# Attentions over 128 keys: fill and row minimum in one VectorE operation per head, query parities in one eviction, values and copies in other places

## The chip, the cores and the metric

The kernel is one program that runs on all 8 cores of one Trainium2 chip, each core with its own batch element; no core waits for another. The metric is the device time of the slowest core in microseconds, and the profile shows the slowest of the eight.

## What is computed

Four layers follow one another on a (128, 256) activation per core: a non-local block, an instance-normalised attention, a decoder block, and a recurrent block. The change lies in the third, whose two attentions have 16 heads of 16 channels, 128 queries and 128 keys:

```python
def attention(q, k, v, mask):
    scores = jnp.einsum('bhqd,bhkd->bhqk', q, k) / jnp.sqrt(jnp.float32(HD))
    scores = scores * mask - 10000.0 * (1.0 - mask)
    probs = jax.nn.softmax(scores, axis=-1)
    return jnp.einsum('bhqk,bhkd->bhqd', probs, v)
ln_out = layernorm(hidden_states, ln1_s, ln1_b)
q, k, v = jnp.split(ln_out @ w_qkv + b_qkv, 3, axis=-1)
x = hidden_states + merge_heads(attention(...q, k, v, ltor_mask)) @ w_ao + b_ao
ln_out = layernorm(x, ln2_s, ln2_b)
q = ln_out @ w_q + b_q
k, v = jnp.split(encoder_states @ w_kv + b_kv, 2, axis=-1)
x = x + merge_heads(attention(...q, k, v, cross_mask)) @ w_co + b_co
```

A third layer norm and a two-layer network with gelu close that block.

## The kernel before, in words

Everything is fp32 and written by hand: one instruction stream per engine, in the order in which it is to run, with semaphores between the streams (a wait on a semaphore stands in the engine's own stream, so all that is behind it in that stream waits too). SyncE starts all loads at the beginning and stores the result at the end. There is no planner; the order of the code is the order of the work.

An attention (`attention(a)`, a = 0 for self, 1 for cross, once in each engine's stream) treats the heads in four groups of four, k = 0 to 3. The steps, with the lines of the kernel before:

- TensorE projects the normalised rows to queries in two halves (L1229, `of_queries`) and, in the self attention, to keys (L1236) and values (L1016 through `project_rows`, called at L1270). The keys and values of the cross attention are made earlier, from the encoder's rows.
- A group's scores are four matmuls of 32 rows each (L1263), two heads to 32 rows. So that one of the two heads falls out, each half of the queries is stored twice, with the rows of the other parity zeroed: VectorE does this for the first half (L788), ScalarE for the second (L540).
- VectorE reads a group's scores from PSUM, scales and multiplies by the mask (`masked`, L797, 128x512). The fill, -10000 where the mask is 0, is added by VectorE for groups 0 and 3 (`filled`, L803) and by GpSimd for groups 1 and 2 (`fills`, L412). VectorE takes the negated row maximum of a group (`maxima`, L809).
- ScalarE takes the exponential head by head, with the row's sum accumulated (L550): sixteen operations, each followed by one that writes the sum out.
- TensorE transposes the four heads of a group (L1306), and VectorE copies them from PSUM (`copied`, L827; the last group half by VectorE, L847, half by ScalarE, L557). Then the transposed weights are multiplied with the values (`context`, L1281, four matmuls per group).
- The row sums' reciprocals (L838, L845) are spread over the head's 16 channels (L839, L554), transposed (`sums_turned`, L1287), copied (L849, L559) and multiplied onto the result (VectorE's `context`, L833). The output projection follows (L1320); it adds onto the residual, which an identity matmul has put there (L1299).

The self attention's values get their bias on VectorE (`values`, L733), straight from PSUM, behind the last row maximum; those of the cross attention on GpSimd (L423). GpSimd's stream is: residual plus bias (L417), cross values, `fills(0)`, `fills(1)`, then a wait for the late loads (L429), four operations that prepare a weight for the fourth layer (L431, L432, twice each), and the fourth layer's products.

`keep_warm(n, bank)` (L1019, L1022) issues n matmuls on a tile of zeros, whose result nobody reads, where TensorE would otherwise stand still.

Of the kernel before, what the change touches and what calls it, by code (L numbers as in the profile page):

```python
# [89 lines left out]
def four_layers(nc, first, cols, rows, kv_mask, bits, enc, masks, wh, wo, w_ff1, w_ff2, w3, maa_w1, maa_w2, td_w1, td_w2,  # L90
                sel, gather, out):
    with ExitStack() as stack:
# [44 lines left out]
        def rv(name):  # L137
# [36 lines left out]
        VE = sb("VE", [P, N])  # L174
        MN = sb("MN", [P, 2, 128])
# [92 lines left out]
        qe_mm, qt_dve, qt_act, ke_mm, kt_dve, kt_ready, ve_mm, v2_ready, fill_ready = (  # L268
            sem(s) for s in ("qe_mm", "qt_dve", "qt_act", "ke_mm", "kt_dve", "kt_ready", "ve_mm", "v2_ready", "fill_ready"))
        sc_mm, sc_masked, sc_filled, sc_nmax, sc_exp, p_tr, p_out, p_out_act = (  # L270
            sem(s) for s in ("sc_mm", "sc_masked", "sc_filled", "sc_nmax", "sc_exp", "p_tr", "p_out", "p_out_act"))
# [91 lines left out]
        def _(pool):  # L363
# [14 lines left out]
            g.tensor_copy(IDENT_B[:, :], IDENT[:, :]).then_inc(ident_b_ready, 1)  # L378

# [27 lines left out]
            def fills(a):  # L407

                for k in POOL_FILLS:
                    pool.wait_ge(sc_masked, 4 * a + k + 1)  # L410
                    hs = slice(4 * k, 4 * k + 4)
                    g.tensor_tensor(SM[:, a, hs, :], SM[:, a, hs, :], FILL[:, a, :].unsqueeze(1).to_broadcast([P, 4, C]),  # L412
                                    ALU.add).then_inc(sc_filled, 1)
# [6 lines left out]
            for par in range(2):  # L420
                pair_of = lambda x: x.rearrange("p (h r d) -> p h r d", r=2, d=D2)[:, :, par, :]
                to = V2[:, 1, :, par * D2:(par + 1) * D2].rearrange("p (h r) d -> p h r d", r=2)[:, :, par, :]
                last = g.tensor_tensor(to, pair_of(VE[:, :]), pair_of(rv("bv_cross")), ALU.add)  # L423
# [32 lines left out]
        def _(act):  # L456
# [78 lines left out]
            def attention(a):  # L535

                s.activation(cell_act[:, a:a + 1], eps[:, :], ACT.Exp)
                act.wait_ge(qe_mm, 2 * a + 2)
                for par in range(2):
                    s.activation(QT[:, a, 2 + par, :], PS[:, 5, 0:C], ACT.Identity, scale=cv("parity", par),  # L540
                                 bias=cv(("bq_self", "bq_cross")[a], 2 + par)).then_inc(qt_act, 1)
                    if a == 0 and par == 0:

                        act.wait_ge(ke_mm, 3)
                        s.activation(KT[:, 0, 1, :], half(7, 0)[:, 1, :], ACT.Identity, bias=cv("bk_self", 1)).then_inc(kt_ready, 1)
                for k in range(4):
                    act.wait_ge(sc_nmax, 4 * a + k + 1)
                    for h in range(4 * k, 4 * k + 4):
                        n = head2(h)
                        last = s.activation(SM[:, a, h, :], SM[:, a, h, :], ACT.Exp, bias=NMX2[:, a, h:h + 1],  # L550
                                            accum_out=RS2[:, a, n:n + 1])
                    last.then_inc(sc_exp, 1)
# [5 lines left out]
                act.wait_ge(rb_tr, 2 * a + 2)  # L558
                s.activation(RBT[:, a, P:N], PS[:, RBT_BANK[1], 0:C], ACT.Copy).then_inc(rbt_ready, 1)  # L559
                s.activation(cell_act[:, 2:3], eps[:, :], ACT.Sqrt)  # L560
# [71 lines left out]
        def _(dve):  # L632
            v = nc.vector

            def step(ins):
                link(dve, dve_chain, ins)
# [91 lines left out]
            def values(a, src):  # L728

                for par in range(2):  # L730
                    pair_of = lambda x: x.rearrange("p (h r d) -> p h r d", r=2, d=D2)[:, :, par, :]
                    to = V2[:, a, :, par * D2:(par + 1) * D2].rearrange("p (h r) d -> p h r d", r=2)[:, :, par, :]
                    last = v.tensor_tensor(to, pair_of(src), pair_of(rv(("bv_self", "bv_cross")[a])), ALU.add)  # L733
                last.then_inc(v2_ready, 1)


# [48 lines left out]
            def attention(a):  # L785
                dve.wait_ge(qe_mm, 2 * a + 1)
                for par in range(2):
                    v.tensor_scalar(QT[:, a, par, :], PS[:, 4, 0:C], cv("parity", par), cv(("bq_self", "bq_cross")[a], par),  # L788
                                    ALU.mult, ALU.add).then_inc(qt_dve, 1)
                    if a == 0 and par == 0:  # L790

                        dve.wait_ge(ke_mm, 2)
# [781 lines left out]
```

## Time and profile before

| | |
|---|---|
| median of 3 runs | 121.06 us (120.81 to 121.53) |
| the profiled execution | 121.91 us |
| its span on the slowest core | 120.1 us (118.2 to 120.1 over the cores) |
| granted TensorE clock, mean of every core | 1.000 (full, 2.4 GHz) |
| busy, share of the span | PE 106.0 us (88%), DVE 75.6 (63%), ACT 65.8 (55%), POOL 27.2 (23%) |

PE is TensorE, DVE VectorE, ACT ScalarE, POOL GpSimd; PEld is TensorE's weight loads, and L550 is line 550. PE's busy time holds the fillers (L1022, 34.6 us), so it doesn't say what bounds the kernel. The chain that ended last is the work followed back from the last instruction, at each step to what released it. Times of single instructions overlap a little: one on VectorE starts before the one before it has fully ended, so the distance between two starts is shorter than the first one's time.

### The profile page before, as it was taken

Reading aid. Unit: us, or ns where it says so; the run is one execution under the profiler, and the core shown is the slowest. Engines: PE = TensorE matmul, PEld = TensorE weight load, DVE = VectorE, ACT = ScalarE, POOL = GpSimd, SP = SyncE. Lnnn points to the kernel's source line nnn. Section 1 sums busy time; section 2 is a strip of 40 time slices with the busy share of each in tenths; the row PEclk is TensorE's granted clock in tenths of the full one; section 3 lists DMA queues with packets and bytes.
Section 4 is the critical chain, followed back from the end, with each engine's and each line's share of the span. In section 5 each row is a group of like instructions: output and inputs, shape, how many; then the busy total and the mean of one; then the engine's idle time right before and its main releaser. Section 6 shows DMA issues by size and latency. Waiting matters only on the chain.

```text
span 120.1 us, 2479 instructions; the slowest of 8 cores (118.2 to 120.1 us)
## 1 busy us (share of the span) xinstructions
PE 106.0 (88%) x941; PEld 74.3 (62%) x941; DVE 75.6 (63%) x204; ACT 65.8 (55%) x184; POOL 27.2 (23%) x53
## 2 busy tenths in 40 slices
PE   6949787999999798979889879899899999998790
PEld 4726444555348676555666546698677999575480
DVE  4047757998256749995659975400629599953732
ACT  2202355897767172996474986576635733231560
POOL 4010204332870502600005920000005419100000
PEclk9999999999999999999999999999999999999999
DMA  2266789999997310000000000000000000000001
GB/s 88 36 178 126 181 276 309 326 289 284 352 327 289 120 53 0 0 0 5 0 0 0 0 5 0 0 0 0 0 5 3 0 5 5 0 0 0 0 0 44
DMA packets 4094, 9.93 MB, mean 83 GB/s; under 512 B 1041, under 2 KB 2674, under 8 KB 3698
## 3 DMA queue, kind: packets, MB, share of 16 engines
q1 hardware_dynamic: 4072, 9.77, 26.4%
q8 instruction: 7, 0.11, 0.4%
q14 instruction: 5, 0.04, 0.1%
q10 hardware_dynamic: 10, 0.00, 0.0%
HBM read 9.64 MB, written 0.13 MB: 81 GB/s over the span
## 4 chain that ended last, share of the span: by engine, by line
PE 52%; ACT 15%; DVE 13%; DMA 11%; SPq 4%; issue 3%; POOL 0%; DVEq 0%
DMA IDENT<-in_masks_dram 11%; ACT AREA L550 10%; PE PS L1022 5%; PE PS L1138 4%; PE PS L1152 4%; PE PS L1339 3%; PE PS L1386 3%; PE PS L1345 3%; DVE AREA L797 2%; PE PS L1010 2%; PE PS L1320 2%; DVE XH L778 2%; PE PS L1229 2%; DVE BST L773 2%; PE PS L1380 2%
## 5 line engine op out<-in xcount | busy, mean ns | idle before, releaser
L1022 PE MATMUL PS<-FILLER 128*128 128x256 bf16 x237 | 34.6, 282 | 1.2 <-POOL FILLER L369 0.9
L1022 PEld LDWEIGHTS PS<-FILLER 128*128 128x128 bf16 x237 | 22.2, 101 | 8.2 <-issue 2.3
L550 ACT ACTIVATE AREA<-AREA,NMX 128x128 f32<-128x128 f32 x32 | 12.3, 388 | 4.1 <-DVE NMX L809 4.1
L696 DVE TENSOR_REDUCE NMX<-PS 128x2 f32<-128x512 f32 x16 | 10.3, 683 | 1.6 <-PE PS L1110 1.5
L503 ACT ACTIVATE AREA<-PS 128x512 f32<-128x512 f32 x16 | 9.0, 596 | 2.3 <-PE PS L1138 2.0
L412 POOL TENSOR_TENSOR AREA<-AREA,FILL 128x512 f32<-128x512 f32 x4 | 5.0, 1273 | 20.2 <-DVE AREA L797 20.2
L1306 PE MATMUL PS<-IDENT,AREA 128*128 128x128 f32 x32 | 5.2, 285 | 1.5 <-ACT AREA L550 0.7
L437 POOL TENSOR_TENSOR WORK<-WORK,SX 128x256 f32<-128x256 f32 x2 | 1.4, 724 | 21.4 <-ACT WORK L585 21.4
L797 DVE SCALAR_TENSOR_TENSOR AREA<-PS,MASKS 128x512 f32<-128x512 f32 x8 | 5.5, 686 | 1.0 <-PE PS L1263 0.9
L550 ACT ACTIVATION_READ_ACCUMULATOR AREA<-AREA,NMX 128x1 f32 x32 | 6.0, 187 | 0.0
L809 DVE TENSOR_REDUCE NMX<-AREA 128x4 f32<-128x512 f32 x8 | 5.5, 684 | 0.5 <-POOL AREA L412 0.5
L1138 PE MATMUL PS<-QS,KS 64*128 64x256 bf16 x32 | 5.5, 272 | 0.2 <-ACT QS L497 0.2
L1306 PEld LDWEIGHTS PS<-IDENT,AREA 128*128 128x128 f32 x32 | 3.4, 140 | 3.6 <-ACT AREA L550 2.2
L1110 PE MATMUL PS<-KS,QS 64*128 64x256 bf16 x32 | 5.0, 271 | 0.3 <-ACT QS L489 0.2
L533 ACT ACTIVATE LNX<-PS,col 128x128 f32<-128x128 f32 x5 | 2.3, 455 | 5.3 <-PE PS L1216 5.3
L883 DVE COPY LNX<-ENC 128x2 f32<-128x2 f32 x2 | 0.2, 166 | 7.4 <-PE PS L1345 7.4
L1152 PE MATMUL PS<-AREA,VV 128*32 128x256 f32 x64 | 4.9, 390 | 0.0
L921 DVE TENSOR_TENSOR_SCAN AREA<-WORK,PS 128x512 f32<-128x512 f32 (+1 forms) x5 | 4.8, 990 | 0.0
L1263 PE MATMUL PS<-KT,QT 32*128 32x128 f32 x64 | 4.0, 320 | 0.7 <-DVE AREA L797 0.6
L477 ACT ACTIVATE KS<-PS,col 128x512 bf16<-128x512 f32 x3 | 2.0, 690 | 4.1 <-PE PS L1037 4.1
L1138 PEld LDWEIGHTS PS<-QS,KS 64*128 64x128 bf16 x32 | 1.8, 94 | 3.7 <-ACT AREA L503 1.8
L1216 PE MATMUL PS<-IDENT,XH 128*128 128x128 f32 x10 | 2.2, 300 | 2.1 <-DVE XH L778 2.1
(276 smaller groups left out, 230.2 us busy)
## 6 DMA issues: line engine op xcount, KB each, us to landing
W<-in_w_ff_dram SPq DMA_DIRECT2D x2, 1024.0 KB, 12.4
W<-in_w_dram SPq DMA_DIRECT2D x1, 2048.0 KB, 15.3
WH<-in_wh_dram SPq DMA_DIRECT2D x2, 768.0 KB, 16.3
SEL<-in_sel_dram SPq DMA_DIRECT2D x1, 704.0 KB, 15.5
row<-in_rows_dram SPq DMA_DIRECT2D x1, 640.0 KB, 17.9
WO<-in_wo_dram SPq DMA_DIRECT2D x1, 512.0 KB, 15.7
BITS<-in_bits_dram SPq DMA_DIRECT2D x2, 192.0 KB
fst<-in_first_dram SPq DMA_DIRECT2D x1, 256.0 KB, 3.0
```

Source lines behind the costliest of these rows:

```text
L412: g.tensor_tensor(SM[:, a, hs, :], SM[:, a, hs, :], FILL[:, a, :].unsqueeze(1).to_broadcast([P, 4, C]), ALU.add).then_inc(sc_filled, 1)
L503: s.activation(PT[:, h, :, :], pair(3 + h % 2), ACT.Exp, scale=float(D1) ** -0.5).then_inc(t_exp, 1)
L550: last = s.activation(SM[:, a, h, :], SM[:, a, h, :], ACT.Exp, bias=NMX2[:, a, h:h + 1], accum_out=RS2[:, a, n:n + 1])
L696: v.tensor_reduce(NMX[:, :, h], pair(h % 3), AX.X, ALU.max, negate=True).then_inc(s_max, 1)
L797: v.scalar_tensor_tensor(out=SM[:, a, 4 * k:4 * k + 4, :], in0=PS[:, SCORES_AT[k][0]:SCORES_AT[k][0] + G, SCORES_AT[k][1]:SCORES_AT[k][1] ...
L809: v.tensor_reduce(NMX2[:, a, 4 * k:4 * k + 4], SM[:, a, 4 * k:4 * k + 4, :], AX.X, ALU.max, negate=True).then_inc(sc_nmax, 1)
L921: v.tensor_tensor_scan(columns(ST3), WS[:, e, 0:n, :].rearrange("p j c -> p (j c)"), kv, 0.0, ALU.mult, ALU.add).then_inc(st_ready, 1)
L1022: mm(pair(bank)[:, 0, :].rearrange("p (r n) -> p r n", r=2), FILLER[:, :], FILLER[:, :].unsqueeze(1).to_broadcast([P, 2, P]), start=True, ...
L1110: last = mm(PS[:, h % 3, q * N:(q + 1) * N], QS[r:r + ROWS1, m, q * 128:(q + 1) * 128], KS[r:r + ROWS1, m, :], start=True, stop=True)
L1138: last = mm(PS[:, 3 + h % 2, k * N:(k + 1) * N], KS[r:r + ROWS1, m, k * 128:(k + 1) * 128], QS[r:r + ROWS1, m, :], start=True, stop=True)
L1152: last = mm(PS[32 * i:32 * i + 32, 6 + j % 2, (j // 2) * N:(j // 2 + 1) * N], VV[:, k, VC * h:VC * h + 32], PT[:, h, k, :], start=(k == 0) ...
L1306: last = tr(PS[:, bank, g * C:(g + 1) * C], SM[:, a, 4 * k + g, :], IDENT[:, :])
```

## The change

- One VectorE operation per head (`tensor_tensor_reduce`, 128x128) adds the fill, negates, writes the result and takes its row minimum, which is the negated maximum. It replaces VectorE's and GpSimd's fills and VectorE's row maxima: 16 operations per attention in place of 8. VectorE goes through the groups one by one, mask and then four of these.
- ScalarE's exponential has scale -1 and waits for its own head, not for its group.
- VectorE writes both parities of a half of the queries in one operation with a broadcast source; the biases of the two parities are summed beforehand on GpSimd (two small operations, `BQS`), and ScalarE writes none.
- The self attention's values: their two matmuls go between the scores of groups 0 to 2; ScalarE copies them to SBUF behind the exponential of head 1, and GpSimd adds the bias (`values(0)`), behind the cross values. GpSimd has no fills left, so its wait for the late loads comes next.
- Group 2's transposed weights are copied by ScalarE (512 columns) and all of group 3's by VectorE; ScalarE copies both halves of the transposed sums. Group 3 is transposed in two halves, each when its two heads are done. TensorE's first transpose of sums goes behind group 3's transposes and waits for VectorE's copy of group 1.
- Banks, fillers (`keep_warm`) and semaphore counts are set to fit.

The diff, cut:

```diff
-POOL_FILLS = (1, 2)
+LOWEST = -3.0e38
+EXP_ENDS = (3, 7, 11, 13, 15)
+VALUES_BEHIND = 1
-PT_BANK = (1, 5, 6, 7)
+PT_BANK = (4, 5, 6, 7)
-CX_BANK, RBT_BANK = (0, 2), (4, 5)
+CX_BANK, RBT_BANK = (0, 2), (5, 6)
...
 @block.gpsimd
             g.tensor_copy(IDENT_B[:, :], IDENT[:, :]).then_inc(ident_b_ready, 1)
+            pool.wait_ge(cols_in, 16)
+            for a, name in enumerate(("bq_self", "bq_cross")):
+                o = COLS[name][0]
+                last = g.tensor_tensor(BQS[:, 2 * a:2 * a + 2], col[:, o:o + 4:2], col[:, o + 1:o + 4:2], ALU.add)
+            last.then_inc(bqs_ready, 1)
...
             pool.wait_ge(ve_ready, 1)
-            for par in range(2):
...
-            last.then_inc(v2_ready, 1)
-            pool.wait_ge(fill_ready, 1)
-            fills(0)
-            fills(1)
+            values(1, "bv_cross")
+            pool.wait_ge(ve_ready, 2)
+            values(0, "bv_self")
 
             pool.wait_ge(late_in, 16 * LATE)
...
 @block.scalar
             def attention(a):
-                act.wait_ge(qe_mm, 2 * a + 2)
-                for par in range(2):
-                    s.activation(QT[:, a, 2 + par, :], PS[:, 5, 0:C], ACT.Identity, scale=cv("parity", par),
-                                 bias=cv(("bq_self", "bq_cross")[a], 2 + par)).then_inc(qt_act, 1)
...
-                for k in range(4):
-                    act.wait_ge(sc_nmax, 4 * a + k + 1)
...
+                for h in range(H2):
+                    act.wait_ge(sc_nmax, H2 * a + h + 1)
+                    n = head2(h)
+                    last = s.activation(SM[:, a, h, :], SM[:, a, h, :], ACT.Exp, bias=NMX2[:, a, h:h + 1], scale=-1.0,
+                                        accum_out=RS2[:, a, n:n + 1])
+                    if h in EXP_ENDS:
+                        last.then_inc(sc_exp, 1)
+                    if a == 0 and h == VALUES_BEHIND:
+                        act.wait_ge(ve_mm, 2)
+                        act.wait_ge(v2_ready, 1)
+                        s.activation(VE[:, :], PS[:, 6, 0:N], ACT.Copy).then_inc(ve_ready, 1)
+                act.wait_ge(p_tr, 5 * a + 3)
+                s.activation(PT2[:, a, 8:12, :], quarter(PT_BANK[2]), ACT.Copy).then_inc(p_out_act, 1)
                 act.wait_ge(rr_ready, 2 * a + 2)
                 s.activation(RB2[:, a, P:N]...
-                act.wait_ge(p_tr, 4 * a + 4)
-                s.activation(PT2[:, a, 14:16, :], quarter(PT_BANK[0])[:, 2:4, :], ACT.Copy).then_inc(p_out_act, 1)
...
+                for e in range(2):
+                    act.wait_ge(rb_tr, 2 * a + e + 1)
+                    s.activation(RBT[:, a, e * P:(e + 1) * P], PS[:, RBT_BANK[e], 0:C], ACT.Copy).then_inc(rbt_ready, 1)
...
 @block.vector
             def attention(a):
+                def queries(e):
+                    dve.wait_ge(qe_mm, 2 * a + e + 1)
+                    o = COLS["parity"][0]
+                    parity = col[:, o:o + 2].unsqueeze(2).to_broadcast([P, 2, C])
+                    src = PS[:, 4 + e, 0:C].unsqueeze(1).to_broadcast([P, 2, C])
+                    v.scalar_tensor_tensor(out=QT[:, a, 2 * e:2 * e + 2, :], in0=src, scalar=BQS[:, 2 * a + e:2 * a + e + 1], in1=parity,
+                                           op0=ALU.add, op1=ALU.mult).then_inc(qt_dve, 1)
...
                 def filled(k):
                     dve.wait_ge(sc_masked, 4 * a + k + 1)
-                    step(v.tensor_tensor(SM[:, a, 4 * k:4 * k + 4, :], SM[:, a, 4 * k:4 * k + 4, :],
-                                         FILL[:, a, :].unsqueeze(1).to_broadcast([P, 4, C]), ALU.add))
-
-                def maxima(k):
...
-                    v.tensor_reduce(NMX2[:, a, 4 * k:4 * k + 4], SM[:, a, 4 * k:4 * k + 4, :], AX.X, ALU.max,
-                                    negate=True).then_inc(sc_nmax, 1)
...
+                    for h in range(G * k, G * k + G):
+                        v.tensor_tensor_reduce(SM[:, a, h, :], SM[:, a, h, :], FILL[:, a, :], -1.0, -LOWEST, ALU.add, ALU.min,
+                                               NMX2[:, a, h:h + 1]).then_inc(sc_nmax, 1)
+
+                for k in range(4):
+                    masked(k)
+                    filled(k)
...
                 copied(1)
-                copied(2)
-                dve.wait_ge(sc_exp, 4 * a + 4)
+                dve.wait_ge(sc_exp, 5 * a + 5)
                 v.reciprocal(RR2[:, a, HB2:H2], RS2[:, a, HB2:H2]).then_inc(rr_ready, 1)
-                dve.wait_ge(p_tr, 4 * a + 4)
-                v.tensor_copy(PT2[:, a, 12:14, :], quarter(PT_BANK[3])[:, 0:2, :]).then_inc(p_out, 1)
-                dve.wait_ge(rb_tr, 2 * a + 1)
-                step(v.tensor_copy(RBT[:, a, 0:P], PS[:, RBT_BANK[0], 0:C]))
+                dve.wait_ge(p_tr, 5 * a + 5)
+                v.tensor_copy(PT2[:, a, 12:16, :], quarter(PT_BANK[3])).then_inc(p_out, 1)
...
 @block.tensor
                     if t == 2:
-                        pe.wait_ge(qt_act, 2 * a + 2)
+                        pe.wait_ge(qt_dve, 2 * a + 2)
                         pe.wait_ge(kt_ready, 2)
-                        keep_warm(5, bank)
+                        keep_warm((5, 9)[a], bank)
                     if t == 3:
                         pe.wait_ge(sc_masked, 4 * a + 2)
-                        keep_warm(5, bank)
-                    for g in range(G):
+                        keep_warm(10, bank)
+                    for g in (0, 1, 3, 2):
+                        if a == 0 and t == 2 and g == 2:
+                            pe.wait_ge(ve_ready, 2)
...
                     if a == 0 and t == 0:
                         of_keys(1)
+                        of_values(0)
+                    if a == 0 and t == 1:
+                        of_values(1).then_inc(ve_mm, 1)
                 pe.wait_ge(sc_masked, 4 * a + 3)
-                if a == 0:
-                    project_rows(PS[:, 6, 0:N], lambda c: weight(2, c), lambda c: LNT[:, 0, c, :]).then_inc(ve_mm, 1)
-                keep_warm((0, 8)[a], 7)
...
+                turned(0, range(G), 1)
+                turned(1, range(G), 2)
+                keep_warm(5, 7)
+                pe.wait_ge(sc_masked, 4 * a + 4)
+                pe.wait_ge(*((biased, 1) if a == 0 else (res_ready, 1)))
+                mm(PS[:, AO_BANK, 0:N], IDENT[:, :], (X2B, X3B)[a][:, :], start=True, stop=False)
+                turned(2, range(G), 3)
+                turned(3, (0, 1), 4)
+                context(0)
+                turned(3, (2, 3), 5)
+                pe.wait_ge(rr_ready, 2 * a + 1)
+                pe.wait_ge(p_out, 3 * a + 2)
+                sums_turned(0)
                 context(1).then_inc(cx_mm, 1)
                 context(2)
```

## Rows read from the trace of the kernel before

**Rows 1.** Chain that ended last, second attention: start us, us, what.

```profile
62.06 0.70 DVE AREA L797
62.78 0.70 DVE AREA L803
...
64.84 6.27 ACT AREA L550 x32
...
71.16 0.66 PE PS L1306 x4
71.82 0.57 PE PS L1281 x16
72.39 0.26 PE PS L1287
72.65 0.36 PE PS L1281 x8
73.01 1.20 PE PS L1320 x4
```

**Rows 2.** The same chain, first attention.

```profile
45.08 0.70 DVE AREA L797
...
56.03 1.20 PE PS L1320 x4
```

**Rows 3.** Groups by line: out<-in xcount | busy us, mean ns of one | idle before.

```profile
L998 DVE SCALAR_TENSOR_TENSOR QRES<-KRES,X 128x128 f32<-128x128 f32 x2 | 0.5, 286 | 0.0
L665 DVE SCALAR_TENSOR_TENSOR KRES<-PS,col,KP 128x256 f32<-128x256 f32 x1 | 0.5, 484 | 0.0
...
L550 ACT ACTIVATE AREA<-AREA,NMX 128x128 f32<-128x128 f32 x32 | 12.3, 388 | 4.1 <-DVE NMX L809 4.1
L550 ACT ACTIVATION_READ_ACCUMULATOR AREA<-AREA,NMX 128x1 f32 x32 | 6.0, 187 | 0.0
```

**Rows 4.** Timeline, VectorE: start us, us, engine, line, operation, out<-in, count.

```profile
51.84 0.48 DVE L733 TENSOR_TENSOR V<-PS,row 128x128 f32<-128x128 f32 x2
52.23 0.68 DVE L827 COPY AREA<-PS 128x512 f32<-128x512 f32 x1
...
53.20 1.28 DVE L827 COPY AREA<-PS 128x512 f32<-128x512 f32 x2
...
96.44 0.17 DVE L912 COPY PS<-col 128x4 f32<-128x4 f32 x1
96.51 0.69 DVE L913 TENSOR_TENSOR PS<-PS,K 128x508 f32<-128x508 f32 x1
```

**Rows 5.** Timeline, TensorE in the first attention.

```profile
46.47 0.72 PE L1022 MATMUL PS<-FILLER 128*128 128x256 bf16 x5
...
48.64 1.13 PE L1016 MATMUL PS<-WH,LNX 128*128 128x256 f32 x4
```

**Rows 6.** Timeline, GpSimd and the VectorE operations beside it.

```profile
40.73 0.88 POOL L423 TENSOR_TENSOR V<-VE,row 128x128 f32<-128x128 f32 x2
...
66.78 0.69 POOL L431 TENSOR_SCALAR QS<-MW,col 128x160 f32<-128x160 f32 x1
...
67.44 0.68 DVE L803 TENSOR_TENSOR AREA<-AREA,FILL 128x512 f32<-128x512 f32 x1
...
67.56 0.94 POOL L432 TENSOR_TENSOR QS<-MW,QS 128x160 f32<-128x160 f32 x1
...
69.25 0.52 POOL L432 TENSOR_TENSOR QS<-MW,QS 128x160 f32<-128x160 f32 x1
...
91.86 0.42 DVE L896 TENSOR_TENSOR WORK<-WORK,LNX 128x256 f32<-128x256 f32 x1
...
92.84 0.72 POOL L437 TENSOR_TENSOR WORK<-WORK,SX 128x256 f32<-128x256 f32 x1
92.84 1.00 DVE L896 TENSOR_TENSOR WORK<-WORK,LNX 128x256 f32<-128x256 f32 x1
```

**Rows 7.** The page: GB/s moved in 40 equal slices of the span.

```profile
GB/s 88 36 178 126 181 276 309 326 289 284 352 327 289 120 53 0 0 0 5 0 0 0 0 5 0 0 0 0 0 5 3 0 5 5 0 0 0 0 0 44
```

More of the change, by code:

```diff
@@ L404, in _, with values @@
             g.tensor_tensor(XN[:, :], XN[:, :], MF[:, :], ALU.mult).then_inc(xn_ready, 1)
[L407 to L413, printed above, removed]
+            def values(a, bias):
+                for par in range(2):
+                    pair_of = lambda x: x.rearrange("p (h r d) -> p h r d", r=2, d=D2)[:, :, par, :]
+                    to = V2[:, a, :, par * D2:(par + 1) * D2].rearrange("p (h r) d -> p h r d", r=2)[:, :, par, :]
+                    last = g.tensor_tensor(to, pair_of(VE[:, :]), pair_of(rv(bias)), ALU.add)
+                last.then_inc(v2_ready, 1)
             pool.wait_ge(rows_b_in, 16)
@@ L537, in attention @@
                 s.activation(cell_act[:, a:a + 1], eps[:, :], ACT.Exp)
-                act.wait_ge(qe_mm, 2 * a + 2)
-                for par in range(2):
-                    s.activation(QT[:, a, 2 + par, :], PS[:, 5, 0:C], ACT.Identity, scale=cv("parity", par),
-                                 bias=cv(("bq_self", "bq_cross")[a], 2 + par)).then_inc(qt_act, 1)
-                    if a == 0 and par == 0:
-                        act.wait_ge(ke_mm, 3)
-                        s.activation(KT[:, 0, 1, :], half(7, 0)[:, 1, :], ACT.Identity, bias=cv("bk_self", 1)).then_inc(kt_ready, 1)
-                for k in range(4):
-                    act.wait_ge(sc_nmax, 4 * a + k + 1)
[L548 to L552, printed above, removed]
+                if a == 0:
+                    act.wait_ge(ke_mm, 3)
+                    s.activation(KT[:, 0, 1, :], half(7, 0)[:, 1, :], ACT.Identity, bias=cv("bk_self", 1)).then_inc(kt_ready, 1)
+                for h in range(H2):
[11 more added lines that the diff above has]
+                s.activation(PT2[:, a, 8:12, :], quarter(PT_BANK[2]), ACT.Copy).then_inc(p_out_act, 1)
                 act.wait_ge(rr_ready, 2 * a + 2)
@@ L785, in attention @@
             def attention(a):
[L786 to L792, printed above, removed]
-                        v.tensor_scalar(KT[:, 0, 0, :], half(6, 0)[:, 0, :], cv("bk_self"), None, ALU.add).then_inc(kt_dve, 1)
+                def queries(e):
[5 more added lines that the diff above has]
+                                           op0=ALU.add, op1=ALU.mult).then_inc(qt_dve, 1)
+                if a == 0:
+                    dve.wait_ge(bqs_ready, 1)
+                    dve.wait_ge(fill_ready, 1)
+                queries(0)
+                if a == 0:
+                    dve.wait_ge(ke_mm, 2)
+                    v.tensor_scalar(KT[:, 0, 0, :], half(6, 0)[:, 0, :], cv("bk_self"), None, ALU.add).then_inc(kt_dve, 1)
+                queries(1)
                 def masked(k):
@@ L1243, in attention, with of_values @@
                 of_queries(1)
+                def of_values(c):
+                    return mm(PS[:, 6, 0:N], LNT[:, 0, c, :], weight(2, c), start=(c == 0), stop=(c == 1))
                 keep_warm((0, 3)[a], 0)
```

73 lines of the change are left out of this document (16 added, 57 removed).

## The prediction

> **What bounds the kernel now.** I read the chain of waits first, then the timeline of the two attentions, then the groups of instructions by line. In the chain over the second attention [rows 1] look for the jump from VectorE to ScalarE: the first mask (62.06 us), the first fill (62.78), and then sixteen exponentials in one unbroken 6.27 us piece from 64.84. After them only TensorE stands on the chain: four transposes (0.66), sixteen value products (0.57), the transposed sums (0.26), eight more products (0.36), and from 73.01 the output projection. So this stage is bounded by when the first exponential starts plus ScalarE's rate, 6.27/16 = 0.39 us a head, plus a tail of 1.9 us. The first attention has the same shape, first mask at 45.08 and output projection at 56.03 [rows 2]. The two stretches, 11 us each, are all that the change touches; whatever shifts their output projections shifts the end of the kernel, since everything behind waits for them.
>
> **The new cost on VectorE.** Each group of four heads is now a mask and four fused fill-and-minimum operations. Mask to the next operation with a wait between them: 62.78 - 62.06 = 0.72 us [rows 1]. The trace has no fused operation, so I build one. Its main part is a two-input pass over 128x128: the two-input rows of that size take 286 ns [rows 3], but two of them without a wait between took 0.48 us together [rows 4], so the second starts 0.20 us after the first. The row minimum must also be written out. ScalarE's accumulating exponentials show that as an operation of its own, 187 ns behind one of 388 [rows 3], yet a head costs 0.39 and not 0.575, so it adds about 0.10. VectorE's smallest operation adds 0.07: the 128x4 copy starts at 96.44 and the next operation at 96.51 [rows 4]. I take **0.28 us a head**, between 0.20 + 0.07 and 0.20 + 0.10. The ends are 0.20 (writing out is free) and 0.286 + 0.187 = 0.47 (nothing overlaps).
>
> VectorE's phase from first mask to first copy is then 4 x (0.72 + 4 x 0.28) = 7.36 us. That is longer than ScalarE's 6.27, so **VectorE takes the bound over**: an exponential needs only its own head now, the first starts 1.03 us behind the first mask instead of 2.78, and the last one is done about 0.8 us after VectorE's last fused operation.
>
> **The tail.** VectorE goes on with copy 0, the reciprocal and its spread, and copy 1, which starts 53.20 - 52.23 = 0.97 us after copy 0 and takes 0.68 [rows 4]. TensorE's first transpose of sums now waits for copy 1. Then the pieces of rows 1 follow in another order: 0.26 + 0.57 + 0.26 + 0.36 = 1.45. With 0.04 for the handover the projection can start 0.97 + 0.68 + 0.04 + 1.45 = 3.14 us after copy 0 starts. The last two transposes, the copies given to ScalarE (one of 512 columns, two of 128) and the last copy on VectorE all end inside this.
>
> **Second attention.** 62.06 + 7.36 + 3.14 = 72.56 against 73.01: 0.45 us gained. **First attention, alone:** 45.08 + 7.36 + 3.14 = 55.58 against 56.03: again 0.45.
>
> **Cheap parts.** The parities: one two-output eviction of 256 columns (484 ns, the nearest row [rows 3]) for two of 128, and ScalarE loses its share; it ends before the first score's turn on TensorE, so I count nothing, and 0.1 per attention if that cover fails. The self values: the four matmuls of 1.13 us [rows 5] move between the scores, half behind group 0 and half behind group 1. With five more fillers (five take 0.72 [rows 5]) group 3's scores come at about 50.5, just ahead of VectorE's fourth mask at 50.6. ScalarE waits for those values behind head 1 until about 47.5; what queues behind it is exponentials, which VectorE feeds slowly enough to let it catch up. The two bias sums on GpSimd near 19.6 us stand in its idle time.
>
> **GpSimd, where the gain goes.** Before, GpSimd's two fills of each attention held back what is queued behind them: four operations that prepare a later weight (0.69 and 0.94, and the pair once more) ran at 66.8 to 69.8 [rows 6]. Their only other wait, for the late loads, is long met: transfers fall silent after the fifteenth slice of 3 us, at 45 us [rows 7]. With the fills gone they run directly behind the self values (two in 0.88 [rows 6]), from about 48 us, in the middle of the first attention's fused operations. And the rows show that the two engines exclude each other when both read two tensors of SBUF: VectorE's addition at 92.84 took 1.00 us against 0.42 at 91.86, ending 0.28 after GpSimd's operation that started with it (0.72) ended; at 67.56 GpSimd's 0.94 against 0.52 at 69.25 ended 0.37 after VectorE's addition of 67.44 did [rows 6]. The fused operation reads scores and fill, both in SBUF. Six GpSimd operations (two of them read one tensor of SBUF; I count them alike) of 0.88 + 0.69 + 0.52 + 0.69 + 0.52 = 3.3 us fall there. Of each some 0.15 (0.52 - 0.37) does not exclude, which leaves 2.4; a mask, which reads one tensor of SBUF, hides 0.7; laid out by hand head by head, the waiting of one head overlaps the next's start, and **1.3 us** stays. The ends are 0 (GpSimd gives way) and 2.4 (no cover). ScalarE's rate hides none of it, as VectorE is the bound there.
>
> **The sum** is -0.45 - 0.45 + 1.3 = **+0.4 us**. The profiled execution took 121.91 us with a span of 120.1, and the median is 121.06; a shift of a stretch that both contain holds for either, so I forecast 121.06 + 0.4 = **121.5 us**, no change by the 0.5% (0.6 us) that a measurement of this kernel can tell.
>
> **Rivals.**
> 1. *GpSimd gives way.* If its operations find no gap between the fused ones and wait until the fourth mask, the 1.3 disappears: 121.06 - 0.9 = 120.2. For it: 67.56, where GpSimd waited. Against: 92.84, where VectorE did.
> 2. *The accumulating operation is dear* (slower). Place: all 32 heads. If reading the minimum out overlaps nothing, by the whole 0.17 of the 128x4 copy [rows 4], a head costs 0.37, and each 0.01 is 0.32 us: +0.4 + 2.9 gives 124.4. It decides from 0.29 on (+0.7). Against it: overlap is what every pair of VectorE rows shows. A kindred form is that a second SBUF stream costs the rate: 128 more columns at (0.70 - 0.286)/384, or 0.14 us a head [rows 1, 3], 121.5 + 4.5 = 126.0. The two-input row without a minimum, 286 ns, shows no such loss [rows 3], so I give this form 0.05. The Trainium skill (Vector Engine (DVE) Microarchitecture Reference, "Points that are easy to get wrong") states that loss: a scalar-tensor-tensor operation with two SBUF sources that aren't bf16 runs at half throughput, as no port is left to read the accumulator back. By that rule the change loses plainly; no row here has such an operation with its accumulator in use.
> 3. *Writing out is free,* 0.20 a head. VectorE then outruns TensorE's scores (with nine and ten fillers at 0.14 [rows 5] group 3's come at 67.1; in the first attention at 50.5) and the phase shrinks to 6.6 and 7.0 us: 1.2 gained in the second attention, 0.8 in the first before GpSimd's share; 120.1 with a contention of about 1.0, 119.1 without.
> 4. *The change removes a wait that costs nothing:* the exponentials still end where they do, since another input is last. The chain speaks against it, as ScalarE has no gap in 6.27 us.
>
> **How the numbers follow.** Forecast (0.25 to 0.31 a head, exclusion as above) 0.42, of which 0.02 is faster, 0.22 the same, 0.18 slower; its own range is 120.5 to 122.5. GpSimd gives way 0.20 (0.14 faster, 0.06 same). Dear operation 0.20, all slower. Free 0.10, nearly all faster. The rest, 0.08, is spread (0.04, 0.02, 0.02, with rival 4 in it). That makes 0.30, 0.30 and 0.40. The range 119.8 to 124.4 leaves out rival 3 without contention (0.04), the halved rate (0.05) and the dearer half of the rest of rival 2, up to 0.47 a head (0.08).
>
> **What would show it.** Right: the fused operations of one group start 0.28 us apart in the second attention; VectorE has no idle time from its first mask to copy 1 there; the preparing operations of GpSimd stand between 48 and 52 us, and fused operations beside them are 0.2 to 0.5 us longer than the others; from first mask to output projection it is 10.5 us in the second attention and 11.8 in the first, where both now take 10.95. Wrong: fused operations of one length in both attentions (no exclusion), a pitch of 0.35 or more, ScalarE still running without gaps (VectorE not the bound), or a granted clock below 1.0 in either attention, since the fillers are placed anew.

## The result and the profile after

The changed kernel takes **119.15 us** (median of 4 runs, 118.98 to 119.55), the kernel before 121.03 in the same comparison: ratio 0.9844 (95% interval 0.9804 to 0.9884), 1.9 us faster. Forecast were 121.5 us and a range from 119.8 to 124.4, so the time lies below the range. A second comparison on another chip gave 119.22 us and 0.9848 (0.9825 to 0.9871).

The profiled execution took 119.06 us with a span of 117.3. All rows here are of core 1 unless another is named, and the granted clock is 1.000 there. The span is best read in five pieces, which the starts on the timelines give on every core:

| piece | before | after |
|---|---|---|
| start to the first attention's first mask | 45.08 | 43.79 |
| first mask to output projection, first attention | 10.90 | 10.47 |
| projection to the next first mask | 6.08 | 6.09 |
| first mask to output projection, second attention | 10.89 | 9.53 |
| projection to the end | 47.15 | 47.42 |

The first piece, loads and the layers ahead, varies from core to core and from one execution to the next (before 43.07 to 45.08, after 42.16 to 43.79 over the cores), so nothing can be read from its total. Of it the change touches only the way from VectorE's eviction of the normalised rows (42.30 before, 40.97 after) to the first mask, and that takes 2.78 and 2.82, the same on all eight cores. In the last piece six of the changed kernel's cores have 47.15 to 47.20, as before; only cores 0 and 1 have 0.2 more, behind the issue of the last store. The attentions' own pieces agree within 0.04 us over the eight cores, in either kernel. So the change is worth 0.43 + 1.36 = 1.79 us, and the experiments below are judged by these pieces. (In the chain of waits the projection starts 0.07 later than on the timeline; there it is 10.54 and 9.60 against 10.95 [rows 1, 2].)

The chain that ended last, over the second attention of the changed kernel (start us, us, what):

```profile
60.35 0.70 DVE AREA L800
...
61.08 0.29 DVE AREA L808
...
66.53 0.20 DVE AREA L808
66.74 0.60 DVE AREA L817
...
67.71 0.60 DVE AREA L817
...
68.46 0.30 PE PS L1279
...
69.95 1.19 PE PS L1309 x4
```

The unbroken 6.27 us of ScalarE [rows 1] are gone from the chain. From the mask (L800) through sixteen fused operations (L808) to copy 1 (L817) VectorE is on it alone, then TensorE to the projection (L1309). The groups by line (out<-in, shape, count | busy us, mean ns | idle before):

```profile
L808 DVE CUSTOM_DVE_ANT_0 AREA<-AREA,FILL 128x128 f32<-128x128 f32 x32 | 8.4, 316 | 0.3
...
L808 DVE DVE_READ_ACCUMULATOR2_ANT NMX<- 128x1 f32 x32 | 2.6, 80 | 0.0
```

So the fused operation is two records: the pass over 128x128, and an 80 ns operation that writes the minimum out. How the two stand in time shows on VectorE's timeline, first group of the second attention:

```profile
61.08 0.29 DVE L808 CUSTOM_DVE_ANT_0 AREA<-AREA,FILL 128x128 f32<-128x128 f32 x1
61.30 0.08 DVE L808 DVE_READ_ACCUMULATOR2_ANT NMX<- 128x1 f32 x1
61.30 0.28 DVE L808 CUSTOM_DVE_ANT_0 AREA<-AREA,FILL 128x128 f32<-128x128 f32 x1
61.51 0.08 DVE L808 DVE_READ_ACCUMULATOR2_ANT NMX<- 128x1 f32 x1
...
61.72 0.08 DVE L808 DVE_READ_ACCUMULATOR2_ANT NMX<- 128x1 f32 x1
```

The write-out of one head starts together with the next head's pass, at 61.30, and the next ones follow at 61.51 and 61.72. A head costs **0.21 us**, not 0.28. ScalarE's pair, from which the forecast took a price, stands otherwise in the trace of the kernel before (second attention):

```profile
65.15 0.19 ACT L550 ACTIVATION_READ_ACCUMULATOR AREA<-AREA,NMX 128x1 f32 x1
65.24 0.39 ACT L550 ACTIVATE AREA<-AREA,NMX 128x128 f32<-128x128 f32 x1
```

There the next pass starts 0.09 behind the start of the write-out. In the first attention VectorE's operations stand beside GpSimd's (lines from the timelines of both engines; the masks and the undisturbed passes between them are left out, but for the one at 48.93):

```profile
46.37 1.01 POOL L420 TENSOR_TENSOR V<-VE,row 128x128 f32<-128x128 f32 x2 [6.09 <-ACT VE L554]
46.52 0.54 DVE L808 CUSTOM_DVE_ANT_0 AREA<-AREA,FILL 128x128 f32<-128x128 f32 x1
46.99 0.54 DVE L808 CUSTOM_DVE_ANT_0 AREA<-AREA,FILL 128x128 f32<-128x128 f32 x1
47.36 0.73 POOL L434 TENSOR_SCALAR QS<-MW,col 128x160 f32<-128x160 f32 x1
48.17 0.68 POOL L435 TENSOR_TENSOR QS<-MW,QS 128x160 f32<-128x160 f32 x1
48.39 0.61 DVE L808 CUSTOM_DVE_ANT_0 AREA<-AREA,FILL 128x128 f32<-128x128 f32 x1
48.84 0.84 POOL L434 TENSOR_SCALAR QS<-MW,col 128x160 f32<-128x160 f32 x1
48.93 0.28 DVE L808 CUSTOM_DVE_ANT_0 AREA<-AREA,FILL 128x128 f32<-128x128 f32 x1
49.14 0.39 DVE L808 CUSTOM_DVE_ANT_0 AREA<-AREA,FILL 128x128 f32<-128x128 f32 x1
49.77 0.52 POOL L435 TENSOR_TENSOR QS<-MW,QS 128x160 f32<-128x160 f32 x1
```

Four of sixteen passes take 0.54, 0.54, 0.61 and 0.39 us instead of 0.28: 0.26 + 0.26 + 0.33 + 0.11 = 0.96. From first mask to copy 0 it is 7.24 us here and 6.31 in the second attention, a difference of 0.93.

### The profile page after: what moved, and what is told of

The parts are those of the page before. It is cut to its first block, busy times and chain, and to the rows that moved or that the text cites. A ratio compares the mean times of both kernels' runs of the same rounds, so it can differ in the third digit from the quotient of the medians.

```text
span 117.3 us, 2536 instructions; the slowest of 8 cores (115.4 to 117.3 us)
## 1 busy us (share of the span) xinstructions
PE 106.8 (91%) x949; PEld 76.0 (65%) x949; DVE 74.7 (64%) x250; ACT 65.9 (56%) x183; POOL 23.4 (20%) x53
## 4 chain that ended last, share of the span: by engine, by line
PE 60%; DVE 25%; ACT 5%; DMA 4%; issue 3%; DVEq 0%; ACTq 0%
PE PS L1008 8%; DVE AREA L808 7%; DVE AREA L800 4%; DMA row<-in_rows_dram 4%; PE PS L1124 4%; PE PS L1138 4%; PE PS L1328 3%; PE PS L1375 3%; PE PS L1334 3%; PE PS L996 2%; DVE AREA L817 2%; PE PS L1309 2%; PE PS L1096 2%; DVE XH L772 2%; PE PS L1215 2%
## 5 line engine op out<-in xcount | busy, mean ns | idle before, releaser
L1008 PE MATMUL PS<-FILLER 128*128 128x256 bf16 x245 | 35.4, 282 | 1.1 <-POOL FILLER L372 0.9
L1008 PEld LDWEIGHTS PS<-FILLER 128*128 128x128 bf16 x245 | 23.2, 101 | 8.3 <-issue 2.6
L808 DVE CUSTOM_DVE_ANT_0 AREA<-AREA,FILL 128x128 f32<-128x128 f32 x32 | 8.4, 316 | 0.3
L800 DVE SCALAR_TENSOR_TENSOR AREA<-PS,MASKS 128x512 f32<-128x512 f32 x8 | 5.5, 685 | 0.5 <-PE PS L1254 0.5
L1254 PEld LDWEIGHTS PS<-KT,QT 32*128 32x128 f32 x64 | 2.5, 182 | 2.2 <-issue 1.1
```

The costliest lines, as they stand in the source:

```text
L800: v.scalar_tensor_tensor(out=SM[:, a, 4 * k:4 * k + 4, :], in0=PS[:, SCORES_AT[k][0]:SCORES_AT[k][0] + G, SCORES_AT[k][1]:SCORES_AT[k][1] ...
L808: v.tensor_tensor_reduce(SM[:, a, h, :], SM[:, a, h, :], FILL[:, a, :], -1.0, -LOWEST, ALU.add, ALU.min, NMX2[:, a, h:h + 1]).then_inc(sc_ ...
L1008: mm(pair(bank)[:, 0, :].rearrange("p (r n) -> p r n", r=2), FILLER[:, :], FILLER[:, :].unsqueeze(1).to_broadcast([P, 2, P]), start=True, ...
L1254: last = mm(PS[:, bank + g, o:o + C], QT[32 * g:32 * g + 32, a, t, :], KT[32 * g:32 * g + 32, a, t // 2, :], start=True, stop=True)
```

## The experiments

Every run has its own small edit to the changed kernel. The distances are read on the timelines of cores 0, 1 and 5, which agree within 0.04 us; those of the last kernel differ from core to core and are given for all eight. Each ratio is to the kernel before in the same comparison, where its median was 121.03 for the changed kernel, 121.52 for the next four, 121.08 for the four behind them and 121.12 for the last two, so ratios compare across the rows and medians only within such a group.

| kernel | mask to copy 0, us (1st / 2nd attention) | mask to projection, us | median us | ratio to before (interval) |
|---|---|---|---|---|
| before | 7.15 / 6.70 | 10.90 / 10.90 | 121.03 | 1 |
| changed | 7.24 / 6.31 | 10.47 / 9.53 | 119.15 | 0.9844 (0.9804 to 0.9884) |
| preparing operations behind the fused ones | 6.81 / 6.31 | 10.03 / 9.53 | 119.14 | 0.9825 (0.9772 to 0.9878) |
| preparing operations in the second attention | 6.81 / 6.87 | 10.03 / 10.09 | 119.31 | 0.9826 (0.9793 to 0.9860) |
| no minimum | 7.11 / 6.14 | 10.33 / 9.36 | 118.99 | 0.9788 (0.9754 to 0.9823) |
| unfused | 8.35 / 8.19 | 11.84 / 11.67 | 123.31 | 1.0144 (1.0114 to 1.0174) |
| sums in another bank | 7.24 / 6.31 | 10.13 / 9.20 | 118.80 | 0.9828 (0.9799 to 0.9857) |
| values and preparing operations late | 6.55 / 6.31 | 9.76 / 9.53 | 118.86 | 0.9824 (0.9809 to 0.9840) |
| both of the last two | 6.55 / 6.31 | 9.61 / 9.20 | 118.41 | 0.9784 (0.9768 to 0.9800) |
| parities back | 7.24 / 6.31 | 10.46 / 9.53 | 118.96 | 0.9834 (0.9816 to 0.9851) |
| copy 2 back on VectorE | 7.24 / 6.31 | 10.61 / 9.68 | 119.45 | 0.9875 (0.9842 to 0.9908) |
| values back on VectorE | 7.45 to 7.85 / 6.31 | 10.67 to 11.07 / 9.52 | 119.74 | 0.9895 (0.9863 to 0.9927) |

**What a head costs: the minimum taken away, and the operation split.** The first leaves the row maximum out of the softmax: an addition of the fill per head, and an exponential with a bias of zero and without the scale of -1.

```diff
-v.tensor_tensor_reduce(SM[:, a, h, :], SM[:, a, h, :], FILL[:, a, :], -1.0, -LOWEST, ALU.add, ALU.min, NMX2[:, a, h:h + 1])
+v.tensor_tensor(SM[:, a, h, :], SM[:, a, h, :], FILL[:, a, :], ALU.add)
```

> The fused operation's row minimum is left out: a plain addition per head in its place, without a minimum that is written out, and the exponentials without a shift by the row's maximum. Theory (writing the minimum out costs no time of its own, since the next operation starts with it): the additions start 0.20 us apart against 0.21, so VectorE's phase in the second attention is 6.1 to 6.3 us against 6.31, and the time within 0.3 of 119.15. Rival (what I forecast: writing out costs 0.07 to 0.10 a head): 16 heads would give back 1.1 to 1.6 us per attention, a phase near 5 and a time near 116.5.

VectorE's timeline without the minimum, second attention:

```profile
61.04 0.69 DVE L801 SCALAR_TENSOR_TENSOR AREA<-PS,MASKS 128x512 f32<-128x512 f32 x1 [0.31 <-PE PS L1254]
61.76 0.90 DVE L809 TENSOR_TENSOR AREA<-AREA,FILL 128x128 f32<-128x128 f32 x4
62.58 0.68 DVE L801 SCALAR_TENSOR_TENSOR AREA<-PS,MASKS 128x512 f32<-128x512 f32 x1
```

From mask to mask it is 1.54 us, with the minimum 1.59. The whole phase shrinks from 6.31 to 6.14, so taking the minimum and writing it out costs 0.17/16 = **0.01 us a head**. The forecast had 0.08.

The second experiment keeps all of the change except the fusion: VectorE adds the fill to a whole group and takes the group's maximum, as two operations of 512 columns.

```diff
-for h in range(G * k, G * k + G):
-    v.tensor_tensor_reduce(SM[:, a, h, :], SM[:, a, h, :], FILL[:, a, :], -1.0, -LOWEST, ALU.add, ALU.min,
-                           NMX2[:, a, h:h + 1]).then_inc(sc_nmax, 1)
+gs = slice(G * k, G * k + G)
+step(v.tensor_tensor(SM[:, a, gs, :], SM[:, a, gs, :], FILL[:, a, :].unsqueeze(1).to_broadcast([P, 4, C]), ALU.add))
+v.tensor_reduce(NMX2[:, a, gs], SM[:, a, gs, :], AX.X, ALU.max, negate=True).then_inc(sc_nmax, 1)
```

> The fused operation alone is undone: VectorE fills a group in one operation of 512 columns and takes its row maxima in another, in the changed order, and the exponentials wait for their group. Theory (the gain is the fused operation's price, 0.21 a head, and the early start it gives ScalarE): a group takes 0.73 + 0.75 + 0.61 = 2.1 us instead of 1.58, first mask to projection grows by 2.0 us in the second attention to about 11.6 and by 1.2 to 2.0 in the first, time 122.4 to 123.2, slower than before the change. Rival (the gain comes from the values, the copies and the order): under 1 us lost in all, at most 120.1.

```profile
61.39 0.69 DVE L800 SCALAR_TENSOR_TENSOR AREA<-PS,MASKS 128x512 f32<-128x512 f32 x1 [0.31 <-PE PS L1254]
62.11 0.69 DVE L808 TENSOR_TENSOR AREA<-AREA,FILL 128x512 f32<-128x512 f32 x1
62.84 0.69 DVE L809 TENSOR_REDUCE NMX<-AREA 128x4 f32<-128x512 f32 x1
63.44 0.68 DVE L800 SCALAR_TENSOR_TENSOR AREA<-PS,MASKS 128x512 f32<-128x512 f32 x1
```

A group costs 2.05 us (61.39 to 63.44) against 1.59. In the second attention, where GpSimd has no part, the accounts are clear: taking GpSimd's fills over and reordering costs 11.67 - 10.90 = 0.77, and fusing gives back 11.67 - 9.53 = 2.14. In the first it gives back 11.84 - 10.47 = 1.37. Without the fused operation the rest of the change loses (ratio 1.0144).

**GpSimd beside the fused operations.** The four preparing operations wait until all sixteen minima of the first attention are there, or, in the other kernel with `pool.wait_ge(sc_masked, 5)` in the same place, until the second attention's first mask is done:

```diff
 pool.wait_ge(late_in, 16 * LATE)
+pool.wait_ge(sc_nmax, 16)
```

> The changed kernel, but GpSimd's four preparing operations wait until the first attention's sixteen fused operations are done. Theory (GpSimd's reads of SBUF hold back VectorE's fused operations): the fused operations that took 0.61 and 0.39 us in the first attention fall to 0.29, the two beside the self values stay at 0.54; first mask to output projection there falls from 10.54 to about 10.1, the second attention stays at 9.60, the time at 119.15 - 0.4 = 118.7. Rival (the first attention is slower by 0.94 because the values stand on TensorE and ScalarE): 10.54 and 119.15, as with the change.

> The same four operations wait for the second attention's first mask instead. Theory: the first attention gains the same 0.4 (10.54 to about 10.1), and in the second three or four fused operations take 0.4 to 0.6 us instead of 0.29, so that first mask to projection grows from 9.60 to 10.1 to 10.6; time 119.2 to 119.7. Rival: 10.54 and 9.60 as with the change, 119.15.

The first takes 0.43 off the first attention and leaves the second alone. The second moves the cost: first attention as short as in the other, second longer by 0.56. Its timelines there:

```profile
61.34 0.68 POOL L435 TENSOR_SCALAR QS<-MW,col 128x160 f32<-128x160 f32 x1
61.45 0.42 DVE L809 CUSTOM_DVE_ANT_0 AREA<-AREA,FILL 128x128 f32<-128x128 f32 x1
61.80 0.28 DVE L809 CUSTOM_DVE_ANT_0 AREA<-AREA,FILL 128x128 f32<-128x128 f32 x1
62.02 0.28 DVE L809 CUSTOM_DVE_ANT_0 AREA<-AREA,FILL 128x128 f32<-128x128 f32 x1
62.10 0.58 POOL L436 TENSOR_TENSOR QS<-MW,QS 128x160 f32<-128x160 f32 x1
62.23 0.60 DVE L809 CUSTOM_DVE_ANT_0 AREA<-AREA,FILL 128x128 f32<-128x128 f32 x1
```

Beside the two-input operation of GpSimd (62.10) a pass takes 0.60. Beside the one-input operation (61.34 to 62.02) one pass takes 0.42 and the next, at 61.80, 0.28; the pass at 62.02 started as that operation ended and ahead of the two-input one. So the exclusion travels with GpSimd's operations, and is larger beside those that read two tensors. The Trainium skill (SBUF — State Buffer, "SBUF: two separate sides") says that VectorE and GpSimd share a pair of ports, which a VectorE operation with two SBUF inputs needs against a GpSimd operation that reads SBUF, and that whoever starts first holds it for its whole instruction. Beside the two-input operations the trace agrees: in the changed kernel the three passes that started soon behind one took 0.54 to 0.61, and the pass at 62.02 here, which started ahead of one, took 0.28 while GpSimd's operation took 0.58 instead of 0.52. Only the end of one excluded nothing: the pass at 50.18 of the changed kernel started 0.11 before the last of them (49.77) ended and took 0.29. Beside the one-input operations it doesn't: in the changed kernel the pass at 48.93 ran its 0.28 wholly within one (48.84 to 49.68), and the next, at 49.14, lost only 0.11.

Next, all of the values' and preparing operations were kept back:

```diff
 pool.wait_ge(ve_ready, 2)
+pool.wait_ge(sc_nmax, 12)
 values(0, "bv_self")
 pool.wait_ge(late_in, 16 * LATE)
+pool.wait_ge(sc_nmax, 16)
```

> All of GpSimd's value tensors of the first attention are kept back: values(0) until 12 heads have their minimum, the two preparing operations until 16 have. Theory (GpSimd's operations beside the fused ones make the whole difference between the two attentions): the first attention's part from mask to copy 0 falls from 7.24 to about 6.4, mask to projection from 10.47 to about 9.65; second unchanged at 6.31 and 9.53; total about 0.8 us below the changed kernel, near 118.3. Rival 1 (the kept-back values are late for the products instead): the part to copy 0 falls, the projection doesn't, and the idle time appears ahead of TensorE's value products. Rival 2 (the difference comes from somewhere else): both unchanged.

Mask to copy 0 fell to 6.55 and the projection followed (9.76), so the values aren't late for the products. Of the remaining 0.24, 0.21 is one pass in the fourth group that stands beside the values (0.49 us). The total fell by less than the 0.71 of this piece, in part for a reason that lies elsewhere: the last piece, projection to end, is 47.37 to 47.46 on all eight cores. Where the time goes shows on core 2's timelines in the fourth layer, first of the changed kernel, then of this one:

```profile
88.02 0.73 POOL L440 TENSOR_TENSOR WORK<-WORK,SX 128x256 f32<-128x256 f32 x1 [37.87 <-ACT WORK L588]
88.04 0.60 DVE L877 SCALAR_TENSOR_TENSOR WORK<-PS,col,SX 128x128 f32<-128x128 f32 x2
88.67 0.42 DVE L882 TENSOR_TENSOR WORK<-WORK,LNX 128x256 f32<-128x256 f32 x1
```

```profile
87.85 0.60 DVE L879 SCALAR_TENSOR_TENSOR WORK<-PS,col,SX 128x128 f32<-128x128 f32 x2
88.16 0.73 POOL L442 TENSOR_TENSOR WORK<-WORK,SX 128x256 f32<-128x256 f32 x1 [34.60 <-ACT WORK L590]
88.49 0.68 DVE L884 TENSOR_TENSOR WORK<-WORK,LNX 128x256 f32<-128x256 f32 x1
```

GpSimd's operation starts level with VectorE's pair in the changed kernel and 0.31 behind it here, and so reaches into VectorE's next addition: 0.68 instead of 0.42. The addition ends 0.28 behind GpSimd's operation, as the one of 92.84 did before the change [rows 6]. So the same exclusion takes back a third of the gain, some 36 us later, on all eight cores. ScalarE, which releases GpSimd there, isn't what is late: GpSimd starts 0.79 us behind the first of ScalarE's four operations (L588) in the changed kernel and 1.12 behind it (L590) here. With the preparing operations alone kept back it is 0.80, and the addition takes 0.42. Why GpSimd starts later is open.

**The tail.** TensorE's first transpose of sums waits for copy 1, because it writes to the bank from which VectorE copies. In another bank the wait falls away:

```diff
-CX_BANK, RBT_BANK = (0, 2), (5, 6)
+CX_BANK, RBT_BANK = (0, 2), (1, 6)
-pe.wait_ge(p_out, 3 * a + 2)
 sums_turned(0)
```

> The transposed factors of the first half go into another PSUM bank than copy 1, so TensorE's turning of them no longer waits for that copy. Theory (the tail from copy 0 to the projection is set by the order of the small operations behind the copies, of which this wait is one): first mask to projection falls by about 0.27 us in each attention, from 10.47 and 9.53 to 10.2 and 9.26, the first part up to copy 0 stays 7.24 and 6.31; total about 0.5 us below the changed kernel, near 118.6. Rival (the tail hangs on the last exps and on the last copy alone): no time changes by more than 0.1 us.

It gains 0.33 in each attention, somewhat more than expected, and nothing ahead of copy 0. The timelines here are a lesson in reading releasers. First the changed kernel, then this one:

```profile
52.01 0.68 DVE L817 COPY AREA<-PS 128x512 f32<-128x512 f32 x1
52.61 0.19 DVE L835 RECIPROCAL RR<-RS 128x8 f32<-128x8 f32 x1
52.84 0.30 PE L1279 MATMUL PS<-IDENT,RB 128*128 128x128 f32 x1 [0.18 <-DVE RR L835]
```

```profile
52.47 0.68 DVE L817 COPY AREA<-PS 128x512 f32<-128x512 f32 x1
52.95 0.27 PE L1279 MATMUL PS<-IDENT,RB 128*128 128x128 f32 x1
```

In the changed kernel TensorE's idle time is put down to the second reciprocal (L835), for which this transpose doesn't wait. It was copy 1: without that wait the transpose starts 0.48 after the copy starts instead of 0.83.

Both edits together (late values and preparing operations, sums in another bank):

> Both of the former. Theory: they add up, since one acts ahead of copy 0 and the other behind it: mask to projection about 9.35 and 9.25, total near 117.8 to 118.1. Rival (what one frees is lost at the next wait): no lower than the better of the two.

They add up in part: in the first attention the bank gives 0.15 on top instead of 0.33. The chain of this kernel says why:

```profile
48.26 0.43 PE PS L1256 x8
48.69 1.02 PE PS L1287 x8
49.71 0.55 PE PS L1010 x5
50.26 0.43 PE PS L1295 x2
50.69 0.44 PE PS L1287 x4
...
51.61 0.36 PE PS L1275 x8
```

From the scores of group 3 (L1256) through transposes, fillers (L1010) and the residual's matmul (L1295) the first attention runs on TensorE, with 0.04 us of issue as its only gap up to the first products (L1275): the next bound, which moving VectorE's work doesn't touch. Five fillers (0.55 us) stand on that chain themselves; no run leaves them out. The last piece is long here too, 47.37 to 47.62 on the eight cores. At 118.41 us this is still the fastest of the kernels, with an interval (0.9768 to 0.9800) wholly below that of the changed one (from 0.9804).

**The other parts, each undone alone.** The parities, as two evictions on VectorE and two on ScalarE:

```diff
-queries(0)
-queries(1)
+for par in range(2):
+    v.tensor_scalar(QT[:, a, par, :], PS[:, 4, 0:C], cv("parity", par), cv(("bq_self", "bq_cross")[a], par),
+                    ALU.mult, ALU.add).then_inc(qt_dve, 1)
...
+for par in range(2):
+    s.activation(QT[:, a, 2 + par, :], PS[:, 5, 0:C], ACT.Identity, scale=cv("parity", par),
+                 bias=cv(("bq_self", "bq_cross")[a], 2 + par)).then_inc(qt_act, 1)
```

> Of the change, the evictions of the query parities alone are put back as they were: two on VectorE and two on ScalarE in each attention. Theory (they lie ahead of the first mask or beside TensorE's first scores, and the phases behind are bounded by VectorE): from first mask to projection no change by more than 0.1 us (10.47 and 9.53); total within 0.3 us of the changed kernel. Rival (the parities in one operation are a good part of the gain): 0.4 us or more slower per attention.

Neither distance moves by more than 0.01 us. Ahead of the first mask, where the parities stand, the way from the normalised rows' eviction takes 2.78 to 2.79 us on all eight cores, as before the change, against 2.82 with it, and from projection to the next mask it is 6.09 to 6.10 either way. So this part is worth nothing here; one operation for both parities even costs 0.04 in the first attention.

Copy 2, back on VectorE:

```diff
-s.activation(PT2[:, a, 8:12, :], quarter(PT_BANK[2]), ACT.Copy).then_inc(p_out_act, 1)
 copied(1)
+copied(2)
```

> Copy 2 goes back from ScalarE to VectorE, between copy 1 and the second reciprocal. Theory (the tail is a chain of small operations in VectorE's order, so 0.60 more ahead of the reciprocal reaches the projection, less the 0.2 to 0.4 that it has of slack): tail from copy 0 to projection longer by 0.2 to 0.5 us in each attention, mask to projection 10.7 to 11.0 and 9.75 to 10.05, the part up to copy 0 unchanged at 7.24 and 6.31; total 0.4 to 1.0 us above the changed kernel. Rival (TensorE's products alone set the tail, and copy 2 is hidden on either engine): no change by more than 0.1 us.

The tail grows by 0.15, less than the theory's 0.2 and more than the rival's 0.1. ScalarE's spread of the second reciprocals comes 2.39 us after copy 0 instead of 1.80, but the second transpose of sums, which needs it, only 2.75 instead of 2.60: TensorE was busy with sixteen products, and 0.44 of the 0.59 disappears behind them.

The self values, back on VectorE behind group 1:

```diff
-pool.wait_ge(ve_ready, 2)
-values(0, "bv_self")
...
-        s.activation(VE[:, :], PS[:, 6, 0:N], ACT.Copy).then_inc(ve_ready, 1)
...
 filled(k)
+if a == 0 and k == 1:
+    dve.wait_ge(ve_mm, 2)
+    for par in range(2):
...
+        last = v.tensor_tensor(to, pair_of(PS[:, 6, 0:N]), pair_of(rv("bv_self")), ALU.add)
+    last.then_inc(v2_ready, 1)
```

> The self attention's values get their bias on VectorE again, straight from PSUM, behind the fused operations of group 1; ScalarE's copy and GpSimd's two operations fall away, and GpSimd's preparing operations come earlier. Theory: 0.39 us of VectorE's time and some 0.3 of waiting for the last scores of group 2 take the place of 0.5 us of exclusion, so the first attention's part up to copy 0 goes from 7.24 to about 7.4 (7.2 to 7.6); second unchanged at 6.31; total within 0.4 us of the changed kernel. Rival (the exclusion hangs on the values alone and the preparing operations cost nothing): about 7.0.

```profile
41.32 0.69 POOL L432 TENSOR_SCALAR QS<-MW,col 128x160 f32<-128x160 f32 x1 [1.88 <-DMA GATHER<-in_gather_dram]
...
46.17 0.48 DVE L815 TENSOR_TENSOR V<-PS,row 128x128 f32<-128x128 f32 x2
47.23 0.69 DVE L794 SCALAR_TENSOR_TENSOR AREA<-PS,MASKS 128x512 f32<-128x512 f32 x1 [0.58 <-PE PS L1257]
```

The size is as expected on six cores (7.45 to 7.53) and above it on two (7.76 on core 5, 7.85 on core 6), and the way is another. These lines are of core 1. GpSimd's preparing operations started at 41.32 us, ahead of the first mask at 42.95, and only the last of them (43.36) still stood beside a pass. On five cores, those with 7.45 or 7.46, no pass is disturbed. So almost nothing was left to exclude, while VectorE's values and the wait of 0.58 for the last scores of group 2, which need the values' bank, cost more than was saved: 1.06 us from 46.17 to 47.23. The two long cores are the exclusion again: there GpSimd waited 2.12 and 2.79 us for the late loads, its last two-input operation fell at 43.22 on core 5 and at 45.41 on core 6, and a pass beside it took 0.60. Placing the values on GpSimd is worth 0.2 to 0.6 us in the first attention.

## Why the prediction was wrong

- **The step that failed** is the price of the fused operation, "0.28 us a head". The main part, 0.20, was sized rightly (0.21); the 0.07 to 0.10 for writing the minimum out was wrong. It was taken from ScalarE, where the forecast put the second record at 0.10 a head [rows 3], and from a small copy on VectorE [rows 4]. The 0.388 for ScalarE's pass and the 0.39 a head don't give 0.10 by themselves; the starts give 0.09. ScalarE's next pass starts 0.09 behind the start of its write-out and VectorE's starts together with it, so the one is no measure of the other; a whole small operation isn't either. The kernel without a minimum puts the write-out at 0.01. With 16 x 0.07 = 1.1 us per attention this one term is the miss: the phase was forecast as 7.36 and is 6.31. The free write-out stood among the rivals with a chance of 0.10.
- **That rival's own bound was wrong too.** TensorE's scores were to hold the phase at 6.6 and 7.0 us. In the second attention the fourth mask started at 65.08, 4.73 after the first, without waiting; group 3's scores were there at 64.75, 4.40 after it, and the forecast had them at 5.04. Ten fillers took 1.27 us there, 0.127 each and not 0.14, which with the nine ahead of them explains some 0.2 of the 0.6; the rest isn't traced. That this rival's 119.1 without contention meets the measured 119.15 is luck: the contention was 0.93, and the scores held nothing up.
- **VectorE takes the bound over:** right. The chain shows it, and VectorE has no idle time from first mask to copy 1 in the second attention.
- **The tail:** 3.14 forecast, 3.29 measured in the chain (66.66, copy 0's start, to 69.95). That copy 1 holds the transpose is shown by the kernel with another bank; the handover takes 0.15 and not 0.04.
- **GpSimd and VectorE exclude each other:** the mechanism was right, and three experiments move it about. The size was 0.93 and not 1.3. Two reasons stand in the rows, though no run parts them: the one-input operations were counted like the two-input ones, and the first preparing operation and the last (47.36 and 49.77) fell beside masks (47.46 and 49.47), where one mask's cover was counted. That GpSimd would give way until the fourth mask is refuted by the passes of 0.54 to 0.61; it waited only for a pass that ran already.
- **The dear accumulating operation** is refuted: the pass takes 0.28 to 0.29 where nothing stands beside it, as the two-input rows of before do [rows 3]. The halved rate that the Trainium skill (Vector Engine (DVE) Microarchitecture Reference, "Points that are easy to get wrong") states for the scalar-tensor-tensor operation isn't seen in this operation.
- **The cheap parts** cost next to nothing, as forecast: 0.04 for the parities, by the run with them undone. The values' matmuls and ScalarE's copy of the values show no cost behind copy 0: from there to the projection the timelines have 3.23 in the first attention and 3.22 in the second.

Put together per attention in the chain: -0.45 forecast, -1.05 for the phase, +0.15 for the tail, -1.35 measured without contention; with 0.93 of contention in place of 1.3 the first gains 0.41. The sum of -1.76 stands where +0.4 was forecast.

## What to carry to other kernels

When an operation brings a second record that writes out an accumulator, price it by the distance between the starts of such operations on the same engine, and where there is none, let both ends have a real chance. Another engine's write-out is a poor stand-in: ScalarE's holds the next pass back by 0.09, and VectorE's cost 0.01. And when work is taken off an engine, look where the operations behind it in that queue move to: GpSimd's preparing operations, freed by the change, cost the first attention 0.43 us, and one wait gave it back there.

## What was not expected of the hardware

- VectorE's 80 ns write-out of the accumulator ran beside the next pass throughout: both start at 61.30.
- A pass with two SBUF inputs beside GpSimd's two-input operations took 0.54 to 0.61 us instead of 0.28; beside its one-input operations of 0.68 and 0.84 us passes took 0.28, 0.39 and 0.42.
- An edit can go with an exclusion far away: keeping four GpSimd operations and the values back in the first attention went, in both kernels that did so, with a VectorE addition in the fourth layer that was 0.26 us longer on all cores; with the four alone kept back it wasn't.
